# First attention of an eight-core kernel: the order of TensorE's steps as a table of letters

## The edit

The rules in `NarrowSteps` are replaced by a table. Each letter of four strings takes the next step of its kind: x an X, H and S a score, P a PV, O the copy of `n_O`, R and W as above. FIRST covers pair 0, EACH is used for pairs 1 to 5, SIXTH and LAST for pairs 6 and 7. The steps of each kind keep their order; the numbers of X, H, S, P, R and W are the same. What is new are their places among each other, and that the copy has a place of its own. Nothing else in the kernel is edited; loads and GpSimd's work that hang on a PV step move with it.

```diff
-    LAG = 2
-    LEAD = 5
+    EACH = (
+        "HRxSxHxSPHxSxHPSxHOxSHxxxSxPHxPSxHSxxWOxxHSxHPxSxHxSPHxxSHxSxPxHSxHxWPOxSHSxxPHxxxSxxHxSxxRHSHxP"
...
         for k, (_, qi) in enumerate(self.units):
-            maxima += [("X", k, qi * BQ + i, c, h) for i in range(BQ) for c in range(qi + 1) for h in range(2)]
...
-                for j in (2 * jj, 2 * jj + 1):
-                    steps += new[:1] + [("H", k, j)] + new[1:2] + [("S", k, j)]
-                    new = new[2:]
-            if 0 <= s - self.LAG < len(double):
-                k, jj = double[s - self.LAG]
-                steps.append(("PV", k, jj))
...
+        order = self.FIRST + (PAIRS - 3) * self.EACH + self.SIXTH + self.LAST
+        left = {letter: iter(steps) for letter, steps in kinds.items()}
+        steps = [next(left[letter]) for letter in order]
...
-                    elif kind == "PV" and step == plan.last["PV", step[1]]:
+                    elif kind == "O":
                         k = step[1]
-                        act.wait_ge(s_pv, plan.at["PV", step] + 1)
+                        act.wait_ge(s_pv, plan.at["PV", plan.last["PV", k]] + 1)
```

More of the change, by code:

```diff
@@ L477 @@
 class NarrowSteps:
-    LAG = 2
-    LEAD = 5
+    FIRST = (
+        "xxxxxxxxxxRxxxxxxxxxxxxxxxHxRSxHxxxSxxHxSxPxHxSxxxHSxHPxSxOHxxxPSxHxSxxxxRPHxSxxxHSxHSxxxxxPHxSH"
+        "xxSxHSxHxPSxOHxxSWHxSxxHSxPHxSHxxSxxHxSPxxxHRSxxxxHxSPxxPxxHxSHSxxxxHPxSHSxxPxxHSWOxHSxxHPxSxHSx"
+        "PRHxxSxxHSHxxxPxSHxSxxRPxxHSHxxPxxSHxSWxHSxPHxS")
+    EACH = (
+        "HRxSxHxSPHxSxHPSxHOxSHxxxSxPHxPSxHSxxWOxxHSxHPxSxHxSPHxxSHxSxPxHSxHxWPOxSHSxxPHxxxSxxHxSxxRHSHxP"
+        "SHxxxSxPxHSHxxxPSxxHxSRHSHxPSxxHxSPOxHSxxHPxSHxxSPHxxSxHRPxSHSxxWxHSxxHPxSHSxxWxHxSHxPSxHSxxPHSx")
@@ L489, in __init__ @@
+    SIXTH = (
+        "xHxPSHxSxPHxxxSHxOSxHxxSPHxSxxHPxxRWxOxSHPSxHxSxWHxSxxHPxSxHxSHxSHPSxxxHSPxHxSHxxSOxxHxxSxHPRxSH"
+        "SPxHxSxHxxSxPxHSHPxSxxHSxHPSxxHSxPxOxHxSHPSHxxxSPxHxSxHRPRSHxSxxWxHxSHxPxSHSxxWHxSxxHPSxHSxxPHSx")
+    LAST = (
+        "xHxxSHPSHSxxPRHSHOxxSHxxxSxPxHxSHxPxSxHSxWOHxxSHPSHxSxxxHSxHPSxHSPHxxSxHSxxHPOSHxSPRHSHPSHSPHSHW"
+        "SHSPHSHPSHPSHSHOWSHSPHSWHSHPSHSPHSHPSHPSHSPHSPPOW")
     def __init__(self):
         self.units = [(p, qi) for p in range(PAIRS) for qi in range(NQ)]
-        double = [(k, jj) for k, (_, qi) in enumerate(self.units) for jj in range(2 * (qi + 1))]
@@ L492, in __init__ @@
-        maxima, until = [], []
+        kinds = {"x": [], "H": [], "S": [], "P": [], "O": [], "R": [], "W": []}
         for k, (_, qi) in enumerate(self.units):
-            maxima += [("X", k, qi * BQ + i, c, h) for i in range(BQ) for c in range(qi + 1) for h in range(2)]
[L495 to L513, removed]
-                for j in (2 * jj, 2 * jj + 1):
-                    if s == 0 and j == 1:
-                        steps.append(("R", 1))
-                        turned = 2
-                    steps += new[:1] + [("H", k, j)] + new[1:2] + [("S", k, j)]
-                    new = new[2:]
-            if 0 <= s - self.LAG < len(double):
-                k, jj = double[s - self.LAG]
-                steps.append(("PV", k, jj))
[L523 to L527, removed]
@@ L528, in __init__ @@
-        steps += [("W", k) for k in late.values()]
+            kinds["x"] += [("X", k, qi * BQ + i, c, h) for i in range(BQ) for c in range(qi + 1) for h in range(2)]
+            kinds["P"] += [("PV", k, jj) for jj in range(2 * (qi + 1))]
+            for kind in "HS":
+                kinds[kind] += [(kind, k, j) for j in range(4 * (qi + 1))]
+            for kind in "ORW":
+                kinds[kind].append((kind, k))
+        order = self.FIRST + (PAIRS - 3) * self.EACH + self.SIXTH + self.LAST
@@ L529, in __init__ @@
+        left = {letter: iter(steps) for letter, steps in kinds.items()}
+        steps = [next(left[letter]) for letter in order]
+        assert len(steps) == sum(len(of) for of in kinds.values())
         self.steps, self.at, self.count = steps, {}, {}
```

## The program it belongs to

```python
qkv = jnp.einsum('bsd,od->bso', x, w_project).reshape(b, s, 3, NUM_HEAD, HEAD_DIM)
q, k, v = jnp.transpose(qkv, (2, 0, 3, 1, 4))
att = jnp.einsum('bhqd,bhkd->bhqk', q, k) / math.sqrt(HEAD_DIM)
att = jnp.where(causal[None, None, :, :], jnp.float32(-1000000000.0), att)
att = jax.nn.softmax(att, axis=-1)
out = jnp.einsum('bhqk,bhkd->bhqd', att, v)
```

## Where the time went without the edit

| | us |
|---|---|
| median of 3 runs | 1237.22 |
| lowest and highest run | 1214.91, 1290.88 |
| span of the profiled execution | 1212.7 |
| busy: TensorE, VectorE, ScalarE, GpSimd | 1099.0, 763.7, 659.9, 257.8 |
| first attention: first to last TensorE step | 62.7 to 547 |
| last of the 640 row maxima (L784) starts | 502.1 |
| busy in all for the row maxima, 640 instructions | 345.7 |
| busy in all for the exponentials, 640 instructions | 295.1 |

### One profiled run, no edit

The page is one execution under the profiler, slowest core; times in us unless marked ns, Lnnn a source line. Parts: engine busy times, 40 slices in busy tenths (PEclk is TensorE's granted clock), DMA queues, the critical chain, the costliest instruction groups (busy, mean ns, idle before and its releaser), DMA issues. The chain is left out here.

```text
span 1212.7 us, 21303 instructions; the slowest of 8 cores (1201.3 to 1212.8 us)
## 1 busy us (share of the span) xinstructions
PE 1099.0 (91%) x7528; PEld 803.1 (66%) x7528; DVE 763.7 (63%) x1736; ACT 659.9 (54%) x1351; POOL 257.8 (21%) x375
## 2 busy tenths in 40 slices
PE   4988999999999999994999997899999999985797
PEld 4754444444444544433888887788888888874797
DVE  3488878888878788504445554655555555543597
ACT  4535667767676767643445642444443545343575
POOL 5011121212212212104212342412212231201100
PEclk9969999999999999956999998899999999997898
DMA  3131051322414040002001000101101100003770
GB/s 105 40 52 17 19 63 23 50 39 34 58 24 54 19 54 2 2 1 75 1 1 37 1 2 10 51 1 36 36 1 36 36 9 27 19 1 121 221 236 9
DMA packets 27267, 49.13 MB, mean 41 GB/s; under 512 B 4891, under 2 KB 20957, under 8 KB 25053
## 3 DMA queue, kind: packets, MB, share of 16 engines
q1 hardware_dynamic: 27165, 47.78, 18.1%
HBM read 34.59 MB, written 0.33 MB: 29 GB/s over the span
## 5 line engine op out<-in xcount | busy, mean ns | idle before, releaser
L784 DVE TENSOR_REDUCE x_own<-n_M 128x1 f32<-128x512 f32 (+3 forms) x640 | 345.7, 601 | 33.3 <-PE n_M L673 25.3
L699 PE MATMUL n_S<-queries,keys 64*128 64x512 f32 (+2 forms) x640 | 230.6, 444 | 10.4 <-ACT X L758 4.5
L673 PE MATMUL n_M<-keys,queries 62*128 62x512 f32 (+2 forms) x640 | 199.1, 425 | 9.1 <-PEq L343 2.3
L673 PEld LDWEIGHTS n_M<-keys,queries 62*128 62x128 f32 x640 | 111.6, 194 | 114.7 <-DVE x_own L784 92.7
L758 ACT ACTIVATE X<-n_S 128x512 f32<-128x512 f32 (+3 forms) x320 | 147.8, 543 | 65.2 <-PE n_S L699 64.7
L758 ACT ACTIVATE N<-n_S 128x512 f32<-128x512 f32 (+3 forms) x320 | 147.3, 544 | 60.1 <-PE n_S L699 59.7
L699 PEld LDWEIGHTS n_S<-queries,keys 64*128 64x128 f32 x640 | 110.4, 191 | 53.5 <-ACT N L758 22.3
L1533 ACT CAST w_ptH<-w_TR 128x512 fp32r<-128x512 f32 x80 | 46.9, 586 | 104.5 <-PE w_TR L1449 104.5
L1466 PE MATMUL w_O<-w_rowsH,w_ptH 128*128 128x256 f32 x320 | 96.1, 300 | 3.9 <-DVE w_ptL L1647 3.3
L1396 PE MATMUL w_S<-xH,w_reach 128*128 128x512 f32 x256 | 89.4, 401 | 1.7 <-DVE w_reach L1599 1.4
L1466 PE MATMUL w_O<-w_rowsH,w_ptL 128*128 128x256 f32 x320 | 90.3, 282 | 0.0
(11 more groups left out here) (278 smaller groups left out, 2506.8 us busy)
## 6 DMA issues: line engine op xcount, KB each, us to landing
e_wS<-in_expert_weights SPq DMA_DIRECT2D x4, 1920.0 KB, 21.0
X<-in_L_attn_x SPq DMA_DIRECT2D x8, 512.0 KB, 7.8
e_wS<-in_expert_weights SPq DMA_DIRECT2D x2, 1536.0 KB, 10.9
e_gate<-gates SPq DMA_DIRECT2D x4, 704.0 KB, 18.9
queries<-oL SPq DMA_DIRECT2D x128, 2.0 KB
mask_own<-in_L_gate_up SPq DMA_DIRECT2D x8, 256.0 KB, 2.8
keys<-xH SPq DMA_DIRECT2D x16, 128.0 KB, 4.7
queries<-xH SPq DMA_DIRECT2D x16, 128.0 KB, 5.4
```

The lines of the kernel that those rows point to most:

```text
L673: m = pe.matmul(out[:, 0:max(width, 2 * P)], ops.side(queries, h)[:, p % 2, i * P:(i + 1) * P], ops.side(keys, h)[:, p % 2, c * TQ:c * TQ ...
L699: m = pe.matmul(S[:, single % BANKS, at:TQ], ops.side(keys, h, 2)[:, p % 2, j * P:(j + 1) * P], ops.side(queries, h, 2)[:, p % 2, qi * TQ ...
L784: dve.tensor_reduce(pieces[:, k % 2, h, i % BQ, c:c + 1], src[:, 0:width], AX.X, ALU.max)\
```

## Timing with the edit

Faster: a run takes 4.6% less time than it did.

| | before | after |
|---|---|---|
| median, us | 1264.05 (4 runs) | 1162.31 (4 runs) |
| lowest and highest run | 1214.91, 1292.94 | 1161.09, 1165.32 |
| span of the profiled execution | 1212.7 | 1160.6 |
| first row maximum starts | 63.3 | 63.7 |
| first X of pair 3 (the 241st) starts on VectorE | 224.4 | 211.0 |

The ratio of undisturbed runs is 0.9542, 95% interval 0.9497 to 0.9586: 4.6% faster. (Some executions of a kernel run at a lower clock, those of the kernel before up to 80 us longer: the ratios leave them out, the medians include them.) VectorE and ScalarE are as busy as they were, 764.4 for 763.7 and 662.9 for 659.9; TensorE's modelled figure fell from 1099.0 to 1057.0. From 493.2 on, the rest of the kernel takes 667 us, against 665 from 547.3 before.

The account below looks back on a forecast made before the run. The prediction took the order on TensorE, not an engine's work, as the bound. Savings of 29 in five pairs, 12 before them and 8 at the end, together 49, gave a span of 1164, a run of 1166 us, range 1148 to 1208.

Parts of the forecast that it names:

- 50 us a pair: Pair length after the change: 46.4 of TensorE work, 0.5 for W, 1.5 for the load, 1.6 for coupling; before 55.75.
- First two pairs: Stretch from 63.2 to 223.84 us: half of VectorE's 23.9 us idle time goes, 12 us saved.
- The end, 8 saved: Behind the last X, 44.5 us before: 6 saved by fewer doubles, 3 by spread PVs, less 1 for W; 36 left.
- The load, 1.5 a pair: A pair's first X is blocked 1 to 3 us by its 12 DMAs, partly covered by banks: 1.5 us a pair.
- Coupling, 1.6: Loss a pair from TensorE and VectorE with equal work and four banks between: 1.6 us, a sixth of 9.4 idle.
- Rows of maxima, 0: From R to its unit's first H, a possible wait of 0 to 3 us once a pair, taken as 0.
- PV among the scores: PV often comes while up to three scores wait for ScalarE, so ScalarE's wait and the fourth score's 0.45 us can go.
- Two engines with equal work: TensorE's sum a pair, 46.4 us, equals VectorE's; with four banks between them both will not be full.
- A: Rival: coupling eats half, X's waiting for banks block scores and ScalarE starves; pair 53 us, kernel 1191; chance 0.20.
- B: Rival: nothing moves, VectorE's wait at W only becomes a wait at X; 1205 to 1215 us; chance 0.12.
- C: Rival: X and score no longer run together in TensorE's halves, each costing 0.24 us; slower, 1234 to 1267; chance 0.06.
- D: Case inside the forecast: behind the last X the clock stays at 2.4 GHz, 28 us there, kernel 1158.

Follow-up runs that it names:

- half the maxima before: Kernel before, each row maximum taken over only the first half of its tile's keys; a pair took 55.9 us.
- W alone: Kernel before, only W moved, from right behind a PV to behind two X's and an H of the next double, units 3 to 27; ratio 1.0012.
- the old rhythm: Changed kernel, but behind the last X a PV behind every fourth score, 8 behind the one it reads, W behind the next PV; median 1181.67, ratio 0.9696.
- the list with gaps of 3, 3 and 6: Kernel before, PVs behind 3, 3 and 6 scores in turn instead of every 4, a W that follows a PV moving with it; ratio 1.0017.
- the run with half the maxima: Changed kernel, each row maximum taken over only the first half of its tile's keys; single run 1157.06 us, one pair 49.5 us.
- PV alone: Kernel before, only PV moved, ahead of the last X and S of its double, a W that follows it going along; ratio 1.0015.
- gaps by rule, short loads: Kernel before with PVs behind 3, 3 and 6 scores, key and query loads bringing a quarter of the columns from pair 2 on; median 1204.39.
- the 59 us: Changed kernel, PVs of pairs 1 to 6 back behind every fourth score, copy behind a unit's last PV; pairs 2 to 6 58.9 to 60.1 us, ratio 1.0001.

## Afterwards

### Why the prediction was right, and where its steps missed

Predicted was 1166 us, 1148 to 1208; measured 1162.31. The span fell by 52.1, forecast 49. The first attention gained 28.5 + 13.8 + 12.2 = 54.5; it began 0.4 later, and the rest of the kernel took 2.0 longer, for which I had put nothing. That the total came within 4 us is in part luck: inside the 50 us a pair terms too large and too small made up for each other.

- **The bound before** ("the order on TensorE, not an engine's work"): shown by the run with half the maxima before, 55.9 us a pair. W alone fits it: VectorE's wait only changed its name.
- **Five pairs, 29 saved**: from the first X of pair 3 to the last, 277.7 us became 249.2: 28.5.
- **"First two pairs", 12 saved**: 161.1 became 147.3, 13.8. The name was wrong: up to 223.84 lie three pairs, by the count of row maxima, so that "from pair 2's to pair 6's first X" is from pair 3's to pair 7's. Pair 0 gained 0.7 us, the next two 6.8 and 6.5.
- **The end, 8 saved**: 45.2 became 33.0, 12.2. The term was too small, and its parts were mis-sized. I took 6 us for fewer doubles, at the low clock; at full clock fewer scores in the old rhythm brought 0.6. I took 3 for the spread of the PVs; at full clock the new rhythm brought 6.6, and the low clock lasted less long.
- **50 us a pair** was near 49.2, but its terms were not. *The load, 1.5 a pair*, was 0.5 once in the slowest core: the table has 31 X's between the R ahead of the load and the first X, and that was nearly enough. The threat itself is real: in the list with gaps of 3, 3 and 6 wait and low clock together made three pairs 5.5 to 6.1 us longer. *W, 0.5 left*: nothing left. *Coupling, 1.6*: as the remainder it is all of the 2.8 between 46.4 and 49.2, but it is no coupling to VectorE's work, as the run with half the maxima shows. *Rows of maxima, 0*: one wait of 1.4 us, in pair 6, and a low clock behind it. I had overlooked that R of unit 26 stands behind the load there, so that its four DMAs were issued behind the load's twelve, from 399.75 on.
- **"PV among the scores"** is the step that failed as put. A PV that comes when three scores wait is no help, as the run with PV alone showed. What helps is other gaps: 3, 3 and 6 by rule shorten a pair, and back at every fourth score the table loses all its gain. But "the wait of the fourth score can go" holds only in the list by rule, 11.7 to 6.5 us in three pairs. In the table the scores wait more for ScalarE, 26.8, and what fell is the X's wait for VectorE, 34.9 to 18.5. That three banks and gaps of three explain the table is therefore argued, not shown.
- **"Two engines with equal work"**: VectorE's 46.4 is not what holds the pair after. With VectorE at 29.9 it is still 49.5. What is left lies on TensorE and its waits for ScalarE, busy 39.9 of 49.2; no run made the exponentials cheaper, and so what sets 49.2 is open.
- **The signs.** As forecast came 49.2 with VectorE busy 46.35, no wait for W, the last X at 460.2. ScalarE's wait for scores was to be halved and fell by less than a third, 37.9 to 26.8; a first X was to wait 1 to 3 us for the load and did not. Of the signs of being wrong one came, that of A: the weight loads of the scores wait longer on ScalarE. It did not tell A from the forecast.
- **Array shapes.** The Trainium skill, "TensorEngine Tiling (Array Packing)", section Key Properties, says that a change of tiling mode drains TensorE. The trace agrees at the entries of a PV, which hold 9.2 us at 33 places in three pairs, waits included. With 0.2 us at every change, 54 by the table and not the 53 counted there, a pair would be 53 us. It is 49.2, so by the prediction's sum the changes that are no entry of a PV do not cost 0.2 each.
- **The rivals.** A (1191) and B (1205 to 1215) did not come as times. B's mechanism, VectorE's wait changing its line, is what W alone did in the old list. C, halves that fall apart: the pair is 2.8 over the sum made with couples intact, which by that sum is room for 12 of 70 to part, where 39 would have eaten the gain. D came on four of eight cores: 28.4 us, near the 28 worked out for it, but the slowest core was not among them.
- **The copy's own step** was costed at nothing; ScalarE's wait for it is 3.7 us in all (5.8 before). No run undid it alone, and its part is open.

What the place of the X's brings is also open in its size. From 53.3 (gaps by rule, short loads), if W is worth the 2.9 that it is in the table, about a microsecond is left down to 49.2 for it and for gaps better than 3, 3 and 6. That the X's of the table suit its gaps and not the old ones is what the 59 us show.

### What to carry to other kernels

Where one in-order engine feeds another through n buffers and also has long blocks of its own, count what lies between two blocks, and not where in its group a block stands: moved within its double the PV brought nothing, with other gaps it did. That n items fit without a wait is a good first guess for the gap, as the rule of 3, 3 and 6 showed; the table gained more with longer waits at that place and shorter ones elsewhere, so judge by the length of a pair. A wait that the profile shows on an engine off the bound may be taken away and come back under another name, and the same move may be worth 3 us in 50 in another order; so test a move in the order it is to live in. Look at what a faster stage meets next: here the operand load was 0.7 us late before, and up to 2.9 in a list that was quicker but left R where it was.

### What the runs showed of the hardware

The granted clock differs between cores that run the same instructions: behind the last X three of eight fell in the kernel before and four in the one after, in one execution each. A short wait can be dear: 2.87 us for a load, then PVs at 1.93 for 1.06 us until some 10 us later, a pair of 59.2 us where 53.7 was possible. It need not be: on core 3 of that execution waits of up to 2.0 us left the clock at 1.00. Nor does the clock fall only behind idle time: in the new end it fell on the slowest core at about 474 us, though TensorE shows as busy for 14.52 of the 14.60 us up to 474.8. It was at 1.00 again from 484, with PVs and scores following each other without a gap; with four scores between PVs it stayed low from 520 nearly to the end, 0.56 in the mean, ScalarE idle 1.99 in each double.
